# One VectorE multiply-and-add per residual tile in place of a ScalarE scaling and a GpSimd addition

### Which function is being tuned?

```python
def _rms(x, w, eps=EPS):
    return x * jax.lax.rsqrt(jnp.mean(x * x, axis=-1, keepdims=True) + eps) * w
...
y = _rms(y, inner_norm_w)
y = y * jax.nn.silu(z)
out = y @ out_proj_w.T
return x + out * RES_MULT
...
h = h + _L0_attn_ref(_layernorm(h, axis=-1), ...)
h = h + _L0_ffn_ref(_layernorm(h, axis=-1), ...)
```

### What does the change do?

`times_root` and `add_residual` go, and one function on VectorE does both in one `scalar_tensor_tensor`, ahead of the tile's statistics. Its waits are the union of the two (the residual has landed, the root is there, the tile is summed).

```diff
@@ -581,21 +581,15 @@
     return n + 3
 
 
-def times_root(act, k, t):
-
-
-    act.wait_ge(k["r_root"], ROOT_STEPS * (1 if t < 4 else 2 if t < 12 else 3))
-    act.wait_ge(k["acc_done"], TILES * (GROUPS - 1) + t + 1)
-    act.activation(k["acc"][:, t, :], k["acc"][:, t, :], ACT.Identity, scale=k["r"][:, t:t + 1]).then_inc(k["scaled"], 1)
-
-
-def add_residual(pool, k, t):
-
-
-    pool.wait_ge(k["resid_in"][t // 4], 16)
-    pool.wait_ge(k["scaled"], t + 1)
-    pool.tensor_tensor(k["acc"][:, t, :], k["acc"][:, t, :],
-                       k["resid"][:, t, :] if t < 8 else k["late_resid"][:, t - 8, :], ALU.add).then_inc(k["h1_done"], 1)
+def with_residual(dve, k, t):
+
+
+    dve.wait_ge(k["resid_in"][t // 4], 16)
+    dve.wait_ge(k["r_root"], ROOT_STEPS * (1 if t < 4 else 2 if t < 12 else 3))
+    dve.wait_ge(k["acc_done"], TILES * (GROUPS - 1) + t + 1)
+    dve.scalar_tensor_tensor(out=k["acc"][:, t, :], in0=k["acc"][:, t, :], scalar=k["r"][:, t:t + 1],
+                             in1=k["resid"][:, t, :] if t < 8 else k["late_resid"][:, t - 8, :],
+                             op0=ALU.mult, op1=ALU.add).then_inc(k["h1_done"], 1)
 
 
 def square_roots(pool, k, batch):
@@ -1134,9 +1128,6 @@
                     wait(act, xdec_done, 12, g, 3 * i)
                     act.activation(x_tok[:, (i + 1) % 2, :, j * P:(j + 1) * P], p_xt[:, :, :], ACT.Identity
                                    ).then_inc(xtok_done, 1)
-                if g == LAST and s in (13, 14):
-                    for t in range(2 * (s - 13), 2 * (s - 13) + 2):
-                        times_root(act, k, t)
                 if g == LAST and s == 15:
                     act.wait_ge(k["ath_step"], 3)
                     act.activation(k["ath"][:, :], k["ath"][:, :], ACT.Ln).then_inc(k["ath_step"], 1)
@@ -1145,8 +1136,6 @@
             act.wait_ge(k["qt_done"], 1)
             act.activation(k["q_t"][:, 0, :, :], p_q.rearrange("p (c m) -> p c m", m=P).bitcast(I16), ACT.Copy,
                            bias=-OFFSET).then_inc(k["qtc_done"], 1)
-            for t in range(4, 8):
-                times_root(act, k, t)
             quantised(1)
 
         @block.vector
@@ -1247,8 +1236,12 @@
                                              ).then_inc(k["ath_step"], 1)
                 if s == 14:
                     for t in range(2):
+                        with_residual(dve, k, t)
+                    for t in range(2):
                         statistics(t)
                 if s == 15:
+                    for t in range(2, 4):
+                        with_residual(dve, k, t)
                     for t in range(2, 4):
                         statistics(t)
                     dve.wait_ge(k["ln_step"], 4)
@@ -1412,9 +1405,6 @@
                                            ).then_inc(hdec_done, 1)
                 if g == LAST and s == 12:
                     square_roots(pool, k, 0)
-                if g == LAST and s in (13, 14):
-                    for t in range(2 * (s - 13), 2 * (s - 13) + 2):
-                        add_residual(pool, k, t)
                 if g == LAST and s == 15:
                     norm_roots(pool, k, 0)
                 if isinstance(g, int) and g == 0 and s == 12:
@@ -1649,9 +1639,6 @@
                     scaled_inputs(tile(t, 2))
                 if exists(u):
                     scaled_hidden(u)
-                if t[1] in (0, 1):
-                    for late in range(8 + 4 * t[1], 12 + 4 * t[1]):
-                        times_root(act, k, late)
             scan_finished(act)
             slots(act, body)
 
@@ -1701,9 +1686,6 @@
                     square_roots(pool, k, 2)
                 if t[1] == 1:
                     norm_roots(pool, k, 1)
-                if t[1] < 4:
-                    for late in range(8 + 2 * t[1], 10 + 2 * t[1]):
-                        add_residual(pool, k, late)
             slots(pool, body)
 
         @block.vector
@@ -1721,6 +1703,8 @@
 
                 nonlocal ln_steps
                 tiles = ((4, 5, 6, 7), (8, 9), (10, 11), (12, 13), (14, 15))[body_no]
+                for t in tiles:
+                    with_residual(dve, k, t)
                 for t in tiles:
                     statistics(t)
                 if body_no in (0, 4):
```

### What does the profiler show before the change?

The page is one execution under the profiler, slowest core; times in us unless marked ns, Lnnn a source line. Parts: engine busy times, 40 slices in busy tenths (PEclk is TensorE's granted clock), DMA queues, the critical chain, the costliest instruction groups (busy, mean ns, idle before and its releaser), DMA issues.

```text
span 1577.7 us, 29204 instructions
## 1 busy us (share of the span) xinstructions
PE 1454.0 (92%) x8726; PEld 1053.7 (67%) x8726; DVE 1268.5 (80%) x2554; ACT 1192.7 (76%) x2916; POOL 621.3 (39%) x911
## 2 busy tenths in 40 slices
PE   6765899999999999999999999999999997688998
PEld 2553677777777777777777777777777775244444
DVE  7333698898988988889888889888898897787884
ACT  2444998788788787887887878878878775667886
POOL 6330223333333333333333333333333336776664
PEclk6886999999999999999999999999999996899999
DMA  5136744444344443444444443444434439000000
GB/s 140 40 90 233 209 167 119 117 126 128 111 126 124 121 123 116 129 122 128 121 124 124 117 131 108 128 122 125 127 113 127 122 98 338 9 15 20 21 21 34
DMA packets 101083, 182.00 MB, mean 115 GB/s; under 512 B 16080, under 2 KB 25296, under 8 KB 99216
## 3 DMA queue, kind: packets, MB, share of 16 engines
q1 hardware_dynamic: 99648, 175.94, 36.7%
q0 software_dynamic: 1280, 4.20, 1.1%
HBM read 164.50 MB, written 15.60 MB: 114 GB/s over the span
## 4 chain that ended last, share of the span: by engine, by line
PE 34%; DVE 25%; DMA 11%; issue 9%; ACT 8%; POOL 4%; DVEq 1%; SPq 0%; ACTq 0%; POOLq 0%
PE p_proj L925 13%; DMA e_row<-ecum_scratch 10%; DVE conv L1299 7%; PE p_o L925 7%; PE p_w L1568 4%; PE p_y L973 3%; PE p_y L975 2%; DVE h_next L1350 2%; DVE y L1334 2%; POOL h_dec L1410 2%; ACT m_t L1071 2%; DVE conv L1286 2%; PE p_s L989 2%; PE p_xt L983 2%; DVE acc L1205 2%
## 5 line engine op out<-in xcount | busy, mean ns | idle before, releaser
L925 PE MATMUL p_proj<-x_hi,wi_hi 128*128 128x512 f32 x768 | 238.6, 433 | 32.0 <-DVE conv L1303 18.1
L1071 ACT ACTIVATE m_t<-cum_row,cum_col 128x128 f32<-128x128 f32 x764 | 242.9, 391 | 13.7 <-DMA cum_row<-cum_scratch 7.1
L1394 POOL TENSOR_TENSOR g_lo<-gate,g_hi 128x256 fp32r<-128x256 f32 x192 | 147.6, 769 | 221.3 <-issue 117.5
L1299 DVE SCALAR_TENSOR_TENSOR conv<-p_proj,half,conv 128x511 f32<-128x511 f32 (+2 forms) x288 | 214.7, 746 | 7.6 <-ACT conv L1106 0.8
L925 PE MATMUL p_proj<-x_lo,wi_hi 128*128 128x512 f32 x768 | 210.3, 396 | 0.0
L925 PE MATMUL p_proj<-x_hi,wi_lo 128*128 128x512 f32 x768 | 208.3, 393 | 0.0
L925 PEld LDWEIGHTS p_proj<-x_hi,wi_hi 128*128 128x128 f32 x768 | 139.0, 191 | 72.9 <-DVE conv L1303 24.0
L1410 POOL TENSOR_TENSOR h_dec<-h_next,e_row 128x256 f32<-128x256 f32 x95 | 78.7, 828 | 274.6 <-DVE h_next L1350 274.6
L1343 DVE TENSOR_TENSOR c_dec<-e_row,c_t 128x512 f32<-128x512 f32 x190 | 130.6, 687 | 64.6 <-DMA e_row<-ecum_scratch 63.5
L1389 POOL TENSOR_TENSOR y_acc<-y_acc,sq 128x256 f32<-128x256 f32 x178 | 131.9, 741 | 108.3 <-ACT sq L1096 101.1
L925 PEld LDWEIGHTS p_proj<-x_lo,wi_hi 128*128 128x128 f32 x768 | 145.9, 190 | 34.1
(11 more groups left out here) (210 smaller groups left out, 2938.9 us busy)
## 6 DMA issues: line engine op xcount, KB each, us to landing
cum_row<-cum_scratch SPq DMA_DIRECT2D x191, 256.0 KB, 3.3
e_row<-ecum_scratch SPq DMA_DIRECT2D x190, 256.0 KB, 3.6
stage<-in_w_in SPq DMA_DIRECT2D x48, 256.0 KB, 3.7
acc<-in_w_ffn SPq DMA_DIRECT2D x12, 1024.0 KB, 7.9
stage<-in_w_ffn SPq DMA_DIRECT2D x48, 256.0 KB, 4.5
stage<-in_w_out SPq DMA_DIRECT2D x24, 256.0 KB, 3.8
tern_scratch<-piece SPq DMA_DIRECT2D x46, 128.0 KB, 1.8
tern<-tern_scratch SPq DMA_DIRECT2D x11, 512.0 KB, 11.9
```

The costliest lines, as they stand in the source:

```text
L925: last = pe.matmul(out, w[c], x[c], start=(p == 0 and c == 0 and not begun), stop=(p == len(passes) - 1 and c == len(w) - 1 and not more))
L1071: ins = act.activation(m_t[:, (s + 1) % 2, h, :], cum_of(g, s + 1)[:, h, :], ACT.Relu, scale=-1.0, bias=cum_col[:, at, h:h + 1])
L1299: dve.scalar_tensor_tensor(out=cv[:, back:], in0=p_proj[j % 2][:, 0:SEQ - back], scalar=half[:, 6 * j + tap:6 * j + tap + 1], in1=cv[:, ba ...
L1394: pool.tensor_tensor(g_lo[:, (s - 1) % 2, :, :], gate[:, :, :], g_hi[:, (s - 1) % 2, :, :], ALU.subtract).then_inc(glo_done, 1)
```

### How long did it take before?

| what | value |
|---|---|
| median of 3 runs | 1577.18 us (1576.08 to 1577.95) |
| the profiled execution | 1579.62 us, its span 1577.7 us |
| TensorE (PE) busy | 1454.0 us, 92% |
| VectorE (DVE) busy | 1268.5 us, 80% |
| ScalarE (ACT) busy | 1192.7 us, 76% |
| GpSimd (POOL) busy | 621.3 us, 39% |
| mean granted clock of TensorE | 0.957 |

### What did the forecast say?

Where the change acts, a loop through VectorE, TensorE and ScalarE's SiLU was taken to bound the kernel. Feed-forward bodies +5.4, mixer +1.0 and handover -2.0 gave +4.4 us on 1577.2; predicted 1581.0 us, range 1575.5 to 1585.5.

### Faster or slower?

The kernel needs nearly the same time, 0.27% less.

| what | before | after |
|---|---|---|
| median of 20 runs each | 1578.61 us (1574.28 to 1581.52) | 1574.01 us (1570.18 to 1579.52) |
| ratio | | 0.9973, 95% interval 0.9964 to 0.9982 |
| the profiled execution's span | 1577.7 us | 1573.8 us |

What follows compares the result with a forecast made beforehand.

Steps and rivals of the forecast that it cites:

- The price of the new operation: VectorE's 16 added multiply-and-adds: 0.740 us each, as the same operation on 128x512 takes, 11.8 us in all.
- VectorE's added work: On the chain in the feed-forward: four operations cost 3.0 us in the first body, and 1.5 us in the fifth.
- The second body: Feed-forward: ScalarE's four scalings (2.45 us) leave the chain, VectorE gets 1.5 us more; the body gains about 1.3 us.
- The handover: Mixer to feed-forward: small VectorE operations last 1.16 and 1.18 us beside GpSimd's additions; without these about 2.0 us come back.
- 1.48 us of new work costs 1.1 us each: Feed-forward's third and fourth bodies: VectorE idled only 0.37 us before the product, so each gets 1.1 us longer.
- The mixer's slots: Slots 14 and 15: 3.0 us more of VectorE on the chain, of which 1 us was expected to remain.
- The rival that the prediction named: GpSimd's additions slow VectorE beyond the handover, mixer slots 13 to 15 included: 5 us more back, about 1575; faster: chance 0.12.

### Why was the prediction wrong?

The main cause of the measured gain is that GpSimd's 16 additions of 1.27 us are gone, mostly because operations of VectorE had stalled until such an addition ended. In the kernel before, with these additions cut to 8 of 512 columns and all else kept, the ratio was 0.9936 (0.9922 to 0.9949), with medians of 1580.2 and 1571.7 us. Put back into the changed kernel as work that nobody waits for, they cost 0.72%, 11.4 us. The traces show the stalls themselves at the handover from the mixer to the feed-forward (2.8 us of VectorE's time, 2.0 us of the chain) and in the feed-forward's third and fourth bodies (1.8 us each). With the additions cut, these three places gave back 5.2 of the 6.8 us between the two traced executions.

In the mixer's last slots VectorE stalled too: in slot 13 its product with `cb` took 1.76 us in place of 0.68, and in slot 14 its gate, an operation that it does once a slot, 1.35 in place of 0.40. With the additions cut, only 0.9 us came back there after the first of them, and no run separates VectorE's stalls from the delay of GpSimd's own next work; the chain before has one addition (1.71 us) in it.

The change is a balance of three terms: with VectorE's new operation cut to 8 columns the changed kernel took 9.5 us less, with the additions put back 11.4 us more, with ScalarE's scalings put back 2.4 us more. 9.5 - 11.4 - 2.4 = -4.3 us, and the change measured -0.27%, 4.3 us. That this comes out to the tenth is luck: each term is uncertain by 2 to 3 us (an estimate from the intervals of its ratio and of the change's). The cut operation kept 0.22 of its 0.74 us. In the run with the additions put back, 3.2 us of the profiled execution's extra time lie in two stretches in which the granted clock fell from 1.00 to 0.76 and 0.77. The three signs do not hang on this, but which of the two large terms is the larger is not settled.

Point by point:

- The price of the new operation, 0.740 us, was right: 0.741 us. The sum of the forecast gives 1577.2 + 4.4 = 1581.6 us; 1581.0 is that, rounded down.
- That it lies on the chain was right too. VectorE's added work was forecast at 3.0 us in the first body (measured +2.7) and 1.5 us in the fifth (+1.3); over the kernel, cutting the operation from 0.74 to 0.22 us took away about 8.3 us of VectorE's time and gave back 9.5 us.
- The second body was forecast 1.3 us shorter, as ScalarE's 2.45 us of scalings leave the chain and VectorE was 2.8 us ahead. Measured: 1.9 us shorter. With the scalings alone cut to 8 columns in the kernel before, that body was 1.5 us shorter.
- The handover was forecast 2.0 us shorter, since small operations of VectorE lasted 1.1 to 1.2 us beside GpSimd's additions. Measured: 2.0 us shorter, the operations now at 0.16 to 0.23 us. The number is in part luck: two operations were counted, of which one takes 0.23 and not 0.16 us when it runs free, and three had stalled. They gave back 2.8 us, of which 0.85 us went into a new wait of ScalarE for TensorE (1343.77 to 1344.63 us after the change).
- The step that failed is the third and fourth bodies, "1.48 us of new work costs 1.1 us each". It took the rest of VectorE's program in them as unchanged. The rows of the kernel before showed otherwise: at 1390.39 and 1391.80 us two small operations lasted 1.16 and 1.00 us, at 1404.55 and 1405.96 us again 1.18 and 0.99 us, each pair beside two additions of GpSimd (from 1390.28 and 1404.43 us, 2.5 us). Without them they take 0.16 and 0.22 us: 1.8 us a body back, the 0.37 us of idle time before the product used up, and 1.4 us of new work added. From the last product of the body to the next body's first, 8.44 us became 7.57 in the third body and 8.45 became 7.58 in the fourth. The bodies came out 1.9 and 0.9 us shorter, 5.0 us from the forecast.
- The other 1.1 us of the third body lie between its first and last product (8.30 us before, 7.23 after), and go with TensorE's clock: the granted clock of that stretch was 0.63 before and 0.76 after. The windows from 1380 to 1397 us show it too, though the window after takes in the start of the fourth body. Before first (us, then busy times of PE, PEld, DVE, ACT and POOL, granted clock, DMA share, GB/s):

```profile
1380.00:1397.00 17.00, 14.61 (x72) 6.86 (x72) 11.86 (x19) 10.76 (x13) 13.39 (x26) 0.82 0.01 1
```

```profile
1380.00:1397.00 17.00, 15.52 (x91) 7.80 (x91) 13.07 (x23) 11.95 (x14) 12.83 (x21) 0.94 0.01 2
```

  TensorE ran part of this stretch at the lower of its two levels (1.2 GHz), a shorter part after the change. This goes with ScalarE's scalings and not with GpSimd's additions. In the four traces of kernels with full scalings in the second body (the one before, the one with the additions cut, the two with the scalings put back) the stretch took 7.7 to 8.4 us at 0.62 to 0.67; in the four without them or with them cut it took 7.2 to 7.4 us at 0.76 and 0.77. Just ahead of it, from the second body's last product to its end, TensorE had 4.2 us of work in 9.2 us in the first four, and in 6.7 to 7.6 us in the others. There is one trace of each kernel, so the size is uncertain.
- The mixer's slots were forecast 1.0 us longer, as 3.0 us of new work of which lifted collisions and idle time take 2. From slot 13's gate on they came out 0.5 us longer; 0.7 us less between the gates of slots 12 and 13, ahead of where the first addition stood and with a wait for a transfer in them, make it 0.2 us shorter in all. Slots 14 and 15 do pay about 1.0 us each for the new operation (this much came back when it was cut), and the rest of the change gave back about 1.6 us of it.

The rival that the prediction named, GpSimd's additions slowing VectorE at more places than the handover, is what happened; its 1575 us is 1 us from the measured 1574.0. It named the places in the mixer, where they gave about 1 us, and most of it was in the third and fourth bodies.

The Trainium skill's page "SBUF — State Buffer", section "Who interferes with whom", says of this: "A DVE instruction with two SBUF inputs contends with a GpSimd instruction that reads SBUF". The trace agrees: the small `tensor_tensor` in the third body, which starts at 1390.39 us, lasts 1.0 us longer than its 0.16 us, until the addition ends.

### What carries over to other kernels?

Work taken off GpSimd can be worth much even where it hardly stands on the chain itself, if VectorE does: here 16 additions of 1.27 us, 20.3 us in all, cost 8.5 us (by the medians with them cut to 8 columns) to 11.4 us (put back into the other kernel). Before pricing such a change, list VectorE's instructions of one line with their longest and shortest durations; a small operation that takes 0.16 us in one body and 1.2 us in another marks a collision. The chain of waits does not name it: it stands there as "issue" in the middle of VectorE's own work, or as a long small operation. Price the removal at every such place and not only at the first one found.

### What did the runs show of the hardware?

- A stall of VectorE lasted until the GpSimd instruction ended, for a small and for a large operation: beside additions of 1.27 us a 128x2 operation of 0.16 us took 1.16 us, and a 128x512 product of 0.68 us that started 0.17 us after an addition took 1.76 us.
- Not every VectorE operation stalls. Beside the same pair of additions, the reciprocals took 0.14 and 0.15 us and a 128x1 `tensor_scalar` 0.21 us, their usual times, while a 128x2 `tensor_scalar` took 1.00 us in place of 0.22. The Trainium skill's page "VectorE: DVE Perf Modes", section "Mode 2×_2P — use both read ports for one tensor", has `tensor_scalar` read one tensor in SBUF through both read ports when its outermost non-unit dimension is even, or odd and equal for source and destination. The slow 128x2 operation fits that, but no run here varied the width.
- The product of VectorE that reads PSUM and one SBUF tile kept its 0.75 us while GpSimd worked: in the changed kernel one ran from 1352.01 us, beside GpSimd work from 1351.11 to 1354.11 us.
- The work of the other engines cost less than its busy time: 16 additions of 1.27 us on GpSimd, 20.3 us in all, cost 8.5 to 11.4 us, and 16 scalings of 0.71 us on ScalarE, 11.3 us in all, cost 2.4 us when put back.
